# Attention over 64 heads: value products by pairs of key tiles, maxima over two banks, four heads of queries and keys in SBUF

## What was changed

Maxima: one reduction over the two banks of a query tile (8 of 1024 columns a head, two pairs of banks) takes the place of 16 reductions over one bank and one over the two halves. Weights: the exponential is taken bank by bank (16 of 512 columns), from a ring of three banks in the place of two pairs; the weights have four slots in the place of two; the value products of two key tiles are issued together, behind the shifted scores of the next tile, and the last pair of a head behind the first shifted scores of the next head. There is one bank O in the place of two; VectorE copies it out after the second maximum of a turn. The order of TensorE in a turn is written out: scores of query tiles 0 and 1 of head n, the rows of head n-1 (now in the ring's banks), tile 2, and then, for each key tile, shifted scores of head n-1, a value pair at every second tile, and a score tile of head n. Queries and keys of four heads lie in SBUF, and the fills of the constant rows are shared by GpSimd and VectorE. In the diff larger blocks of removed lines are left out ("..."): they stand in the functions above.

```diff
...
-    BANKS = 2
-    UNITS = 2 * QT
-    STEPS = 3
-    PLAN = [0] * 3 + [1] * UNITS + [0] * 3 + [1, 0]
+    RING = 3
+    SLOTS = 4
+    DEPTH = 4
     with ExitStack() as stack:
         m = Space(nc, name, stack)
-        qs = [m.sb(f"qs{s}", [P, SEQ], BF16) for s in range(2)]
-        ks = [m.sb(f"ks{s}", [P, SEQ], BF16) for s in range(2)]
+        qs = [m.sb(f"qs{s}", [P, SEQ], BF16) for s in range(DEPTH)]
+        ks = [m.sb(f"ks{s}", [P, SEQ], BF16) for s in range(DEPTH)]
         vs = [m.sb(f"vs{s}", [P, QT * VW + 32 - VW]) for s in range(2)]
-        pt = m.sb("pt", [P, 2, SEQ])
-        mx = m.sb("mx", [P, QT, 2])
-        nm = m.sb("nm", [P, QT])
+        pt = m.sb("pt", [P, SLOTS, SEQ])
+        mx = m.sb("mx", [P, QT])
         d1 = m.sb("d1", [P, QT])
         d2 = m.sb("d2", [P, QT])
         mp = m.sb("mp", [P, QT, PARTS], BF16)
         out = m.sb("out", [P, 2, QUART])
-        first = [m.ps(f"first{k}") for k in range(BANKS)]
-        second = [m.ps(f"second{k}", [P, 2, GRP]) for k in range(2)]
-        O = [m.ps(f"O{k}") for k in range(2)]
-        loaded = [m.sem(f"loaded{s}") for s in range(2)]
+        first = [m.ps(f"first{k}", [P, 2, GRP]) for k in range(2)]
+        second = [m.ps(f"second{k}") for k in range(RING)]
+        O = m.ps("O")
+        loaded = [m.sem(f"loaded{s}") for s in range(DEPTH)]
         stored = [m.sem(f"stored{s}") for s in range(2)]
...
         pool = Steps(m.sem("pool"), "v")
         LOADS = 6
...
+
+        def since(n, k):
+            return not isinstance(n, int) or n >= k
+
+        def run(eng, turn):
+
+            turn(0, 0, True, False)
+            turn(1, 1, True, True)
+            turn(2, 2, True, True)
+            with eng.Fori(0, (AN - 4) // DEPTH) as k:
+                for s in range(DEPTH):
+                    turn(k * DEPTH + 3 + s, (3 + s) % DEPTH, True, True)
+            turn(AN - 1, 3, True, True)
+            turn(AN, 0, False, True)
         with nc.Block() as block:
             @block.sync
             def _(eng):
-                eng.wait_ge(ready, 8)
...
-                for s in range(2):
+                for s in range(DEPTH):
                     load(s, s)
                 def body(n, s):
...
+                    eng.wait_ge(*s_pe.did(n, f"s{QT - 1}1"))
+                    load(n + DEPTH, s)
+                    store(n, s % 2)
...
+                for s in range(DEPTH):
+                    nc.gpsimd.memset(qs[s][64:P, :], 0.0).then_inc(q_filled, 1)
+                    eng.wait_ge(q_filled, s + 1)
                 def values(n, s, again):
                     if again:
-                        eng.wait_ge(*b_pe.did(n - 2, f"v{QT - 1}"))
+                        eng.wait_ge(*v_pe.did(n - 2, f"v{QT // 2 - 1}"))
                     nc.gpsimd.tensor_copy(vs[s][:, 0:QT * VW], Vh[:, bass.ds(n * (QT * VW), QT * VW)]).then_inc(*pool.does("v"))
                 tiles(eng, AN, 2, values)
             @block.tensor
             def _(eng):
-                def maxima(n, s, again):
-                    eng.wait_ge(loaded[s], (n // 2 + 1) * LOADS * 16 if isinstance(n, int) else (n - s) * (LOADS * 8) + LOADS * 16)
-                    for u in range(UNITS):
-                        k = u % BANKS
-                        if u >= BANKS:
-                            eng.wait_ge(*a_dve.did(n, f"m{u - BANKS}"))
-                        elif again or (isinstance(n, int) and n):
-                            eng.wait_ge(*a_act.did(n - 1, f"row{k}"))
-                        qt, half = divmod(u, 2)
-                        nc.tensor.matmul(first[k][:], qs[s][0:STACK, qt * P:(qt + 1) * P], ks[s][0:STACK, half * GRP:(half + 1) * GRP],
-                                         start=True, stop=True).then_inc(*a_pe.does(f"n{u}"))
-                        yield True
-                    eng.wait_ge(*a_dve.did(n, "p3"))
+                def scores(n, s, u):
+                    if u == 0:
+                        eng.wait_ge(loaded[s], LOADS * 16 if isinstance(n, int) and n < DEPTH else (n - s) * (LOADS * 16 // DEPTH) + LOADS * 16)
+                    if u >= 2:
+                        eng.wait_ge(*m_dve.did(n, f"m{u - 2}"))
+                    elif since(n, 1):
+                        eng.wait_ge(*m_dve.did(n - 1, f"m{QT - 2 + u}"))
                     for half in range(2):
+                        last = nc.tensor.matmul(first[u % 2][:, half], qs[s][0:STACK, u * P:(u + 1) * P], ks[s][0:STACK, half * GRP:(half + 1) * GRP],
+                                                start=True, stop=True)
+                    last.then_inc(*f_pe.does(f"f{u}"))
+
+                def rows(n):
+                    eng.wait_ge(*m_dve.did(n, "p3"))
+                    for half in range(2):
+                        if since(n, 1):
+                            eng.wait_ge(*e_act.did(n - 1, ("e61", "e70")[half]))
                         for t in range(4):
-                            last = nc.tensor.matmul(first[half][SHIFT:SHIFT + PARTS, t * P:(t + 1) * P], mp[:, 4 * half + t, :], eye16[:],
+                            last = nc.tensor.matmul(second[half][SHIFT:SHIFT + PARTS, t * P:(t + 1) * P], mp[:, 4 * half + t, :], eye16[:],
                                                     start=True, stop=True)
...
+                        last.then_inc(*r_pe.does(f"row{half}"))
+
+                def shifted(n, s, t):
+                    if t == 0:
+                        eng.wait_ge(*r_act.did(n, "row1"))
+                    for half in range(2):
+                        k = 2 * t + half
+                        if k >= 3:
+                            eng.wait_ge(*e_act.did(n, f"e{(k - 3) // 2}{(k - 3) % 2}"))
+                        elif k == 0 and since(n, 1):
+                            eng.wait_ge(*e_act.did(n - 1, "e71"))
+                        nc.tensor.matmul(second[(k + 2) % RING][:], ks[s][0:SHIFT + PARTS, t * P:(t + 1) * P], qs[s][0:SHIFT + PARTS, half * GRP:(half + 1) * GRP],
+                                         start=True, stop=True).then_inc(*s_pe.does(f"s{t}{half}"))
+
+                def values(n, s, p):
+                    eng.wait_ge(*e_act.did(n, f"e{2 * p + 1}1"))
+                    if p == 0:
+                        eng.wait_ge(*pool.did(n, "v"))
+                        if since(n, 1):
+                            eng.wait_ge(*o_dve.did(n - 1, "out"))
+                    for t in (2 * p, 2 * p + 1):
                         for c in range(4):
-                            last = nc.tensor.matmul(O[s][32 * c:32 * c + 32, 0:QUART], vs[s][:, t * VW:t * VW + 32], pt[:, t % 2, c * QUART:(c + 1) * QUART],
+                            last = nc.tensor.matmul(O[32 * c:32 * c + 32, 0:QUART], vs[s][:, t * VW:t * VW + 32], pt[:, t % SLOTS, c * QUART:(c + 1) * QUART],
                                                     start=(t == 0), stop=(t == QT - 1))
-                        last.then_inc(*b_pe.does(f"v{t}"))
-                        step(t * STEPS + 2)
+                    last.then_inc(*v_pe.does(f"v{p}"))
+
+                def turn(n, s, mx_, wt):
+                    if mx_:
+                        scores(n, s, 0)
+                        scores(n, s, 1)
+                    if wt:
+                        rows(n - 1)
+                    if mx_:
+                        scores(n, s, 2)
                     for t in range(QT):
-                        step(t * STEPS)
-                        if t >= 2:
-                            eng.wait_ge(*b_act.did(n, f"e{t - 2}"))
-                        elif again:
-                            eng.wait_ge(*b_act.did(n - 1, f"e{QT - 2 + t}"))
+                        if wt:
+                            shifted(n - 1, (s - 1) % DEPTH, t)
+                            if t == 0 and since(n, 2):
+                                values(n - 2, s % 2, QT // 2 - 1)
+                            elif t and t % 2 == 0:
+                                values(n - 1, (s - 1) % 2, t // 2 - 1)
+                        if mx_ and t + 3 < QT:
+                            scores(n, s, t + 3)
+                    if not mx_:
+                        values(n - 1, (s - 1) % 2, QT // 2 - 1)
+                run(eng, turn)
+
+            @block.scalar
+            def _(eng):
+                nc.scalar.preload_act_table_set("exp_and_others")
+                eng.wait_ge(q_filled, DEPTH)
+                eng.wait_ge(k_filled, 2 * DEPTH + 2)
+
+                def turn(n, s, mx_, wt):
+                    if not wt:
+                        return
+                    w, sw = n - 1, (s - 1) % DEPTH
+                    for half in range(2):
+                        eng.wait_ge(*r_pe.did(w, f"row{half}"))
+                        if since(w, 2):
+                            eng.wait_ge(*s_pe.did(w - 2, f"s{QT - 1}1"))
+                        nc.scalar.activation(qs[sw][SHIFT:SHIFT + PARTS, half * GRP:(half + 1) * GRP], second[half][SHIFT:SHIFT + PARTS, :],
```

(115 more changed lines are left out.)

22 lines of the change are left out of this document (removed).

## What the kernel has to compute

```python
def _L1_attn_ref(x, W_Q, W_K, W_V, W_O):
    D_MODEL = 128
    NUM_HEADS = 16
    HEAD_DIM = D_MODEL // NUM_HEADS
    ...
    q, k, v = (proj(W_Q), proj(W_K), proj(W_V))
    ...
    scores = jnp.einsum('bhqd,bhkd->bhqk', q, k) / math.sqrt(HEAD_DIM)
    attn = jax.nn.softmax(scores, axis=-1)
    ctx = jnp.einsum('bhqk,bhkd->bhqd', attn, v)
    ...
```

## The kernel as it stood

| what | value |
|---|---|
| time, median of 3 runs | 5776.83 us (5773.63 to 5781.22) |
| profiled execution, its own time | 5774.65 us |
| its span in the trace | 5772.8 us |
| mean granted clock of TensorE | 0.863 of full speed |
| busy share of the span | PE 76%, weight loads 51%, VectorE 52%, ScalarE 37%, GpSimd 34% |
| heads of attention | first matmul for maxima at 2517.4 us, last exponential from 3598.2 us on |

### Its profile

One profiled execution on the slowest core, in us unless ns is written; L12 is line 12 of the kernel. 1 busy time (PEld: TensorE's weight loads), 2 busy tenths in 40 slices (PEclk: granted clock), 3 DMA queues, 4 the chain that ended last, 5 costly groups with the idle time before them and its releaser, 6 DMA issues. The chain is left out here.

```text
span 5772.8 us, 89210 instructions
## 1 busy us (share of the span) xinstructions
PE 4402.2 (76%) x27539; PEld 2945.1 (51%) x27539; DVE 2998.7 (52%) x6037; ACT 2154.4 (37%) x3351; POOL 1976.4 (34%) x1862
## 2 busy tenths in 40 slices
PE   5999999999999986568888888799952221662685
PEld 2888888888888883322222222466620011552222
DVE  4555555555555555647776776211156660222682
ACT  4443444444344433345555555233332210221314
POOL 1766666666666640230000000000023317445140
PEclk7999999999999998779999999699975555996797
DMA  1000000000000000120000000000000001663120
GB/s 43 1 1 1 1 1 1 1 1 1 1 1 1 1 1 6 54 56 21 18 21 20 19 21 23 15 1 0 0 3 0 0 15 38 189 186 83 57 80 18
DMA packets 153526, 144.91 MB, mean 25 GB/s; under 512 B 27496, under 2 KB 128912, under 8 KB 152784
## 3 DMA queue, kind: packets, MB, share of 16 engines
q1 hardware_dynamic: 141168, 123.11, 7.4%
q0 software_dynamic: 8192, 12.63, 1.2%
q10 hardware_dynamic: 3936, 5.79, 0.3%
HBM read 115.65 MB, written 25.79 MB: 25 GB/s over the span
## 5 line engine op out<-in xcount | busy, mean ns | idle before, releaser
L1478 DVE TENSOR_REDUCE l1h_mx<-l1h_first 128x1 f32<-128x512 f32 x1024 | 662.6, 687 | 185.5 <-PE l1h_first L1394 183.9
L1468 ACT ACTIVATE l1h_pt<-l1h_second 128x1024 f32<-128x1024 f32 x512 | 522.8, 1023 | 411.9 <-PE l1h_second L1426 410.1
L780 POOL TENSOR_TENSOR l0s_Al<-l0s_An,l0e_level 128x512 f32<-128x512 f32 x448 | 576.2, 1303 | 172.3 <-DVE l0s_An L666 122.3
L683 DVE TENSOR_TENSOR l0s_W<-l0s_B,net_eye 128x512 f32<-128x512 f32 x384 | 262.3, 689 | 619.8 <-PE l0s_B L426 619.8
L1394 PE MATMUL l1h_first<-l1h_ks,l1h_qs 72*128 72x512 bf16 x1024 | 389.7, 403 | 42.6 <-DMA l1h_ks<-attn_k 30.9
L426 PEld LDWEIGHTS l0s_B<-l0s_U,l0s_Al 128*128 128x128 f32 x3072 | 372.4, 192 | 80.5 <-issue 80.5
L605 ACT ACTIVATE l0s_U<-l0s_C 128x512 f32<-128x512 f32 x384 | 229.3, 597 | 485.8 <-PE l0s_C L426 485.8
L426 PE MATMUL l0s_B<-l0s_U,l0s_Al 128*128 128x128 f32 x3072 | 374.1, 275 | 0.8 <-DVE l0s_U L683 0.8
L1380 POOL COPY l1h_vs<-l_Vh 128x72 f32 (+1 forms) x64 | 15.5, 242 | 1044.8 <-PE l1h_O L1415 1044.7
L426 PE MATMUL l0s_C<-l0s_W,l0s_T 128*128 128x128 f32 x2560 | 347.6, 279 | 28.0 <-DVE l0s_W L683 23.4
L1415 PE MATMUL l1h_O<-l1h_pt,l1h_vs 128*32 128x256 f32 x4096 | 357.4, 419 | 4.9 <-ACT l1h_pt L1468 4.2
(11 more groups left out here) (544 smaller groups left out, 8596.3 us busy)
## 6 DMA issues: line engine op xcount, KB each, us to landing
l2e_w<-in_sparse_w SPq DMA_DIRECT2D x256, 128.0 KB, 2.2
l2e_wo<-in_sparse_wo SPq DMA_DIRECT2D x128, 128.0 KB, 2.7
l3s_qr<-gla_q SPq DMA_DIRECT2D x64, 256.0 KB, 4.7
l1h_qs<-attn_q SPq DMA_DIRECT2D x192, 48.0 KB
l1h_ks<-attn_k SPq DMA_DIRECT2D x192, 48.0 KB
sparse_y<-l2e_y SPq DMA_DIRECT2D x128, 64.0 KB, 2.0
attn_k<-l1p_part SPq DMA_DIRECT2D x40, 128.0 KB, 2.3
attn_ctx<-l1h_out SPq DMA_DIRECT2D x256, 9.0 KB
```

The source lines that it names most:

```text
L683: nc.vector.tensor_tensor(dst[:, hs[j], :], bank(B[j]), over_heads(masks["eye"][:], 4), ALU.add).then_inc(*dve_main.does(f"w{l}{j}"))
L780: nc.gpsimd.tensor_tensor(Al[l % 2][:, hs[j], :], An[s][:, hs[j], :], over_heads(masks["level"][:, l * P:(l + 1) * P], 4), ALU.mult).then_ ...
L1468: nc.scalar.activation(pt[:, t % 2].rearrange("p (a b) -> p a b", a=2), second[t % 2][:], ACT.Exp, scale=float(AD) ** -0.5).then_inc(*b_ac ...
L1478: nc.vector.tensor_reduce(mx[:, u // 2, u % 2:u % 2 + 1], first[u % BANKS][:], AX, ALU.max).then_inc(*a_dve.does(f"m{u}"))
```

## On the chip

The edit saved 2.6% of the run time.

The changed kernel took 5625.99 us in the median of 4 runs (5621.13 to 5628.82), the kernel before 5777.62 us (5773.63 to 5781.22): ratio 0.9735, 95% interval 0.9724 to 0.9747, or 152 us less. The profiled execution of the changed kernel has a span of 5626.2 us.

What follows compares the result with a forecast made beforehand. It took VectorE's maxima plus the head's end to bound the kernel before, about 16.8 us a head. Loops, row-copy lead and copy made about 14.3 us; 63 heads times 2.5 us saved some 155 us: 5630 us, range 5570 to 5715 us.

Steps and rivals of the forecast that it cites:

- the early scores: End of a head: the change lets the next head's first scores run before the row matmuls; no size of its own.
- The step on what bounds the kernel before: Inside a head VectorE's maxima set the order, 2.07 us a key tile, about 11 us; the head's end takes 6 us.
- The step on the time of a head after the change: Three two-tile loops of about 3.3 us, some 3.7 us before the first and 1.2 us for the copy: about 14.3 us.
- The step on what does not set the period: Per head after the change, VectorE needs about 11.5 us and TensorE about 11.9 us; neither should set the period.
- The wider reductions: VectorE's maxima: 8 of 1024 columns replace 16 of 512, estimated 1.17 us apart, 9.4 us a head.
- The late keys: Key loads in the attention stage: 52.5 us in 28 waits, to go when loads run four heads ahead.
- The value pairs: Value products of two key tiles issued together, a term of 1.1 us in the two-tile loop.
- The clock: TensorE idles so often its clock halves: loop over 4.5 us, 17.5 us a head, about 5820 us; chance of slower 0.08.

## Afterwards

### Why the prediction was right, and where its account was not

**The main cause.** A head's time is the stretch of VectorE's maxima plus the standstill, from the last maximum of a head to the first of the next. Only the second part became shorter: the means over all heads are 11.9 and 4.8 us before, 12.2 and 2.2 us after. The change lets the first scores of the next head be issued ahead of the row matmuls and copies of the head before, since the rows no longer use the banks of the maxima. This is worth about two thirds of the 152 us. With it alone undone (first scores behind the first shifted scores, later ones two places later) the changed kernel took 5941.53 us; with spare matmuls besides, whose output nothing reads and which held TensorE's clock up, it took 5723.00 us, 108 us (1.9%) more than the change by the ratios to the kernel before (0.9923 against 0.9735), with maxima of 12.1 us and a standstill of 4.0 us. From the other side, the kernel before with spare matmuls and keys loaded four heads ahead gained 50 us of the 152 us (ratio 0.9916). The two meet: all that is new without the early scores, clock held, is worth 47 us, the old order with clock and keys mended 50 us, and the early scores make the rest. The prediction named the early scores as one of four things that the change does, without a price for any of them; it forecast the time of a head as a sum along a loop.

**The step on what bounds the kernel before** said that VectorE's maxima at 2.07 us a key tile take about 11 us of a head and a standstill at its end the other 6 us. That was right in kind and nearly in size (11.9 and 4.8 us in the mean).

**The step on the time of a head after the change** said a loop of exponential, value pair, scores and shifted scores of 3.3 us, three times, with 3.7 and 1.2 us around it, about 14.3 us. As put, these terms add to 14.8 us and not to 14.3. Measured were 3.0 us for two of the loops, 3.8 us for the one in which scores wait for the third maximum, and 4.6 us from the last pair of a turn to the pair behind the next rows: 14.4 us by the timeline, 14.45 us in the mean. So the picture of the loop was sound, with errors that cancelled: two loops were put 0.3 us too long, and the copy of O, which waits 1.4 us for its values and holds up the third maximum behind it, was left out. With 14.8 us the same working gives about 5650 us, still in the range; that 5630 us came within 4 us of the 5625.99 us measured is in part luck. What sets the 3.0 us of a loop was not taken apart: with value products tile by tile it stayed at 1.5 us a tile.

**The step on what does not set the period** put VectorE at 11.5 us a head and TensorE at 11.9 us. In the 14.4 us of a head they were busy 10.6 and 12.7 us, and more work for VectorE alone cost nothing, as the next step shows.

**The wider reductions** were put down as VectorE's saving. They are worth nothing here: with 16 reductions of 512 columns in the new order the ratio was 0.9737 against 0.9735. VectorE waited for scores anyway, and each wait became shorter by what the maxima became longer.

**The late keys** were read from a row with 52.5 us in 28 waits. That row holds the first head: behind it 12.5 us in 26 waits are left, and the changed kernel keeps 42.8 us in two. The kernel before with keys four heads ahead gained 22 us, which is more than the waits; TensorE's clock fell behind 21 of 61 heads there in the place of 37.

**The value pairs** (the value products of two key tiles issued together) were a term of the loop, with no price against single tiles. They cost time: tile by tile, in the same order and banks, the kernel took 5585.57 us, 28 us less than the change by the ratios.

**The clock** stood in the prediction only as the way to a slower end, a fall to half that would give 5820 us. It was already part of the time before: TensorE waits 1.7 us at the end of each head, and behind 37 of 61 such waits the clock fell; in the head shown it averaged 0.62 to 0.64 over the next 4.6 us. These heads took 17.0 us, the others 16.1 us. After the change it was 1.00 in a whole head. With spare matmuls in that wait the kernel before took 5731.85 us, 35 us less. And the danger was real: with the first scores late again the granted clock was 0.50 for about 10 us of a head of 20 us, and the time 173 us above the kernel before. The Trainium skill, "TensorE: Matmul & The Clock Gate", in "Part 1: The HAM clock gate (the "warmup" mystery)", says that the clock has two states and is set by how busy the engine has lately been; the windows at 0.50 and 1.00 agree, and so does the gain from matmuls whose output nothing reads. Its section "HAM oscillation — how this bites in real kernels" tells of a kernel that is throttled anew in each tile by a recurring wait; here the waits of 1.7 us are shorter than those that it tells of, and the clock fell behind 37 of 61 of them.

### What to carry to other kernels

When one engine is a queue in program order, look first for the stretch in which its partner stands still between two rounds, and ask which buffer ties the next round's start to the last one's tail: here it was the bank that rows and maxima shared. Read a wait's total next to the time of its first occurrence, since a fill at the start can make most of it. And before a reordering is credited, hold TensorE's clock up with spare matmuls in the old and the new order: 35 us in the kernel before, where the change gained 152, and 219 us of one loss, were that. And read several rounds before one is taken for all: here heads of 16.1 and 17.0 us stood side by side.

### What the runs showed of the hardware

That matmuls whose output nothing reads make a kernel faster was no part of the prediction: 14 of 256 columns a head took 35 us off the kernel before, and 27 a head took 219 us off the one with the first scores late. In the kernel before TensorE stood 1.6 to 1.7 us at the end of every head, and behind 37 of 61 such waits the granted clock fell (0.62 to 0.64 over the next 4.6 us in one head); behind the 24 others it stayed at 1.00, so a wait of that length alone does not settle it. In the changed kernel, with waits of at most 0.8 us in the heads looked at, it was 1.00. How the length of a single wait and the load around it share in this was not tried.
